# Writing out TensorE's program in the second attention of a two-layer transformer block

### What is the reference?

```python
q = proj(query, Wq, bq); k = proj(key, Wk, bk); v = proj(value, Wv, bv)
A = jnp.einsum('bhtd,bhsd->bhts', q, k)
Brel = jnp.einsum('bhtd,tsd->bhts', q, pos_k)
scores = (A + Brel) / math.sqrt(DK)
scores = jnp.where(m, neg, scores)
attn = jnp.where(m, 0.0, jax.nn.softmax(scores, axis=-1))
x = jnp.einsum('bhts,bhsd->bhtd', attn, v)
x = x + jnp.einsum('bhts,tsd->bhtd', attn, pos_v)
...
return x @ Wo.T + bo
```

### What does the change do?

In `phase_c`, TensorE's program calls its body sixteen times with constants in place of `slots`, which builds the loop. Waits then compare with constants, and no branch goes back. `slots` is still what all other engines of the phase use.

```diff
@@ -1711,7 +1711,9 @@
                     pe.wait_ge(m["pos_ready"], n + 1)
                     output(n)
 
-                slots(pe, body, tail)
+                for s in range(NS):
+                    body(s, s % 2, s == 0, s == NS - 1)
+                tail()
```

### What did one profiled run look like?

One profiled execution on the slowest core, in us unless ns is written; L12 is line 12 of the kernel. 1 busy time (PEld: TensorE's weight loads), 2 busy tenths in 40 slices (PEclk: granted clock), 3 DMA queues, 4 the chain that ended last, 5 costly groups with the idle time before them and its releaser, 6 DMA issues. The chain is left out here.

```text
span 1794.0 us, 54592 instructions
## 1 busy us (share of the span) xinstructions
PE 1420.9 (79%) x20654; PEld 1177.7 (66%) x20655; DVE 1220.6 (68%) x3797; ACT 773.8 (43%) x1433; POOL 437.4 (24%) x453
## 2 busy tenths in 40 slices
PE   5999998378999915777777787777787669999998
PEld 3777776378998914666666666666676546666665
DVE  4777777546666634777868787867776576666665
ACT  2555555223333313444444444444444334554443
POOL 1355454730000033333333333323330000000000
PEclk9999999689999957888988888888899769999999
DMA  2222221362222156555555464545552033333333
GB/s 83 72 70 77 78 69 46 108 76 67 69 68 70 56 109 116 98 99 95 104 94 102 90 105 93 105 85 103 92 102 58 2 100 121 120 106 106 106 120 104
DMA packets 145537, 158.96 MB, mean 89 GB/s; under 512 B 16500, under 2 KB 99444, under 8 KB 145224
## 3 DMA queue, kind: packets, MB, share of 16 engines
q1 hardware_dynamic: 127656, 132.89, 32.6%
q0 software_dynamic: 9248, 19.25, 4.8%
q10 hardware_dynamic: 8448, 4.20, 0.8%
HBM read 112.80 MB, written 43.45 MB: 87 GB/s over the span
## 5 line engine op out<-in xcount | busy, mean ns | idle before, releaser
L1535 PEld LDWEIGHTS c_bank<-c_q_ops,c_k_ops 96*128 96x128 bf16 x4096 | 128.1, 99 | 57.3 <-issue 45.7
L2046 PE MATMUL d_bank<-d_prod,d_w_f 128*128 128x512 f32 x320 | 164.8, 598 | 0.0
L1426 DVE TENSOR_TENSOR c_att<-c_bank,c_pos 32x64 f32<-32x64 f32 x512 | 127.9, 250 | 46.5 <-PE c_bank L1616 21.1
L1535 PE MATMUL c_bank<-c_q_ops,c_k_ops 96*128 96x16 bf16 x4096 | 129.9, 180 | 34.8 <-issue 34.7
L1269 ACT ACTIVATE c_sc<-c_bank 128x512 f32<-128x512 f32 x128 | 76.4, 597 | 182.4 <-PE c_bank L1544 181.6
L971 PE MATMUL e_bank<-w_w,e_hT 128*128 x1152 | 141.9, 277 | 0.2 <-DVE e_hT L928 0.2
L928 DVE TENSOR_SCALAR e_hT<-e_bank,w_b 128x256 f32<-128x256 f32 x288 | 119.3, 477 | 32.5 <-PE e_bank L48 32.5
L1834 ACT ACTIVATE d_hid<-d_bank 128x512 f32<-128x512 f32 x160 | 93.9, 596 | 108.3 <-PE d_bank L48 106.3
L46 PE MATMUL d_bank<-d_xT_h,d_w_h 128*128 128x512 f32 x192 | 137.1, 714 | 0.0
L971 PEld LDWEIGHTS e_bank<-w_w,e_hT 128*128 128x128 f32 x1152 | 136.4, 194 | 0.6 <-issue 0.6
L350 POOL DMA_INDIRECT x_slots<-a_xr,a_slot_i x128 | 125.9, 984 | 36.9 <-issue 35.0
(11 more groups left out here) (343 smaller groups left out, 3595.1 us busy)
## 6 DMA issues: line engine op xcount, KB each, us to landing
d_gate_rows<-d_gate_parts SPq DMA_DIRECT2D x128, 256.0 KB, 5.5
c_k_ops<-c_k_parts SPq DMA_DIRECT2D x96, 256.0 KB
c_q_ops<-c_q_parts SPq DMA_DIRECT2D x96, 128.0 KB, 3.6
e_xs<-x_slots SPq DMA_DIRECT2D x72, 128.0 KB, 2.1
y_slots<-e_y SPq DMA_DIRECT2D x72, 128.0 KB, 1.8
c_k_parts<-c_k_p SPq DMA_DIRECT2D x16, 512.0 KB
a_ctx_f<-in_ctxT SPq DMA_DIRECT2D x16, 256.0 KB, 2.9
x<-in_x SPq DMA_DIRECT2D x16, 256.0 KB, 3.1
```

The lines of the kernel that those rows point to most:

```text
L1426: ins = dve.tensor_tensor(att[k * SQ:(k + 1) * SQ, bs, t], out[:, k // 2, :, t], pos[u * SQ:(u + 1) * SQ, :, k, bs].rearrange("p t b -> p ...
L1535: pe.matmul(out[:, b // 2, h, :, b % 2], k_ops[:, par, h, bb * 2 * S:(bb + 1) * 2 * S], q_ops[:, par, h, bb // 2, t0:t0 + QT, bb % 2], sta ...
L2046: pe.matmul(ps_out[par][:], w_f[:, at:at + D], prod[:, b, :], start=u == 0, stop=u == UNITS - 1).then_inc(m["prod_free"], 1)
```

### How long did it take before?

| | before |
|---|---|
| median of three runs | 1810.46 us |
| profiled execution, its own time | 1795.95 us |
| span of the profiled execution | 1794.0 us |
| TensorE (PE) busy, matmuls | 1420.9 us, 79% |
| weight loads (PEld) | 1177.7 us, 66% |
| VectorE (DVE) | 1220.6 us, 68% |
| ScalarE (ACT) | 773.8 us, 43% |
| GpSimd (POOL) | 437.4 us, 24% |
| instruction queues (q8, q14) | 135 and 50 packets, 2.21 and 0.41 MB |

### Faster or slower?

The edit saved 0.9% of the run time.

The changed kernel takes 1792.37 us (median of 20 runs, 1782.15 to 1803.85) against 1808.8 us for the kernel before (20 runs, 1804.32 to 1816.85). That is 16.4 us or 0.9% less; the ratio is 0.991, with a 95% interval of 0.989 to 0.9931. The forecast was 1780 us.

A forecast was written before the change was run, and what follows sets the result against it. TensorE was taken to set the second attention's pace, by its matmuls and its standstills for instructions. Gains of 26 and 6 us, about 32 us, less 2 us given back, made 30 us: 1780 us, range 1757 to 1803 us.

The forecast's parts named there:

- the blocks behind the branch are 4.3 us longer because of it, six times, 26 us: Second attention, TensorE's loop: the block behind the backward branch takes 48.66 us, the next 44.36 us; this difference goes.
- 1.92 us ahead of the mask matmul: TensorE's standstill in the middle of the loop's body, read as the wait for the query operands to land; it stays.
- the twelve blocks gain 0.5 us each (6 us): Second attention: an estimated further gain for each of twelve blocks, 6 us, as a written-out block was shorter than the middle block.
- The block that the estimate leaned on: A written-out block before the change, 41.58 us, 2.8 us under the middle block; other engines were out of their loops too.
- 2 us would be given back as longer waits for VectorE: Second attention: 2 us taken off the sum of about 32 us, as TensorE would wait longer for VectorE.
- The way to the other side: Written-out instructions arrive no faster; TensorE stands still elsewhere, half a microsecond more per twelve blocks, 1816 us; slower by over 0.3%: 0.06.

### Why the forecast had the sign and about half of the size, and what it missed

The forecast was 30 us less, and 16.4 us were measured. The main cause of the gain is shown: TensorE's backward branch made it stand still for instructions that had not arrived. With the loop and its register waits kept, and only a prefetch hint added for TensorE's branch, the kernel took 1786.9 us against 1807.2 us, 20.3 us less. Writing TensorE's program out brought 16.4 us (1808.8 to 1792.4 us), so the removed branch is enough to account for all of it. The traces show the instructions arrive late: 3.75 us of standstill at the branch, with a packet of instructions that began 1.70 us behind the branch's start, and 135 packets of TensorE's instructions against 126 with the hint and 124 written out.

Point by point:

- That the blocks behind the branch are 4.3 us longer because of it, six times, 26 us: right in mechanism for the blocks behind the branch, and near in size to what came when the other engines' branches were out of the way too. With TensorE written out and a hint on VectorE's branch the kernel took 24.7 us less than before, and with every engine written out 28.3 us less. But the sixth time, the entry to the loop, shows nothing, and the trace has no branch there: ahead of the first looped block TensorE stood still for 5.81 us before and for 5.36 us after. Five times 4.3 us is 21.5 us, so that 26 came out near is in part luck.
- That 1.92 us ahead of the mask matmul is a wait for the query operands and stays: not borne out. After the change the standstill there was 0.90 us in one block and at or near nothing in most others. It also moved with the place of the program. TensorE's instructions arrived 256 at a time (128 matmuls with their weight loads between two standstills, 7 packets for a block of 1775 instructions), and the place where one such 256 ends and the next begins is called a step here. With every block of the written-out program begun 19 instructions ahead of a step, the standstill was there in ten of the fourteen blocks behind the first looped one, 1.10 to 2.18 us, and with the blocks begun at another place it was all but gone. That speaks for instructions and not for operands.
- That the twelve blocks gain 0.5 us each (6 us) from waits against constants: the blocks in the middle of the loop's body became 0.5 us shorter in the two traces (45.2 to 44.7 us), with 1775 instructions of TensorE in place of 1783 or 1784 but 7 packets as before; yet no time shows it as a gain of its own. The hinted loop, with all its register waits, took 1786.9 us, and the written-out program 1792.4 us; their intervals against the kernel before overlap (0.9811 to 0.99, and 0.989 to 0.9931), so which is faster stays open. The block that the estimate leaned on, 41.58 us long and written out in both kernels, took 46.52 us in the trace of after, so its length had been no measure of writing out.
- That 2 us would be given back as longer waits for VectorE: this is the step that failed. VectorE's own loop goes back at the same point of a block and costs it 2.7 to 3.0 us of standstill each time. While TensorE stood still there for longer, that cost nothing: a hint for VectorE's branch in the kernel before left it at 1813.5 us against 1808.2 us, ratio 1.002 (0.9997 to 1.0044). With TensorE written out the same hint took the time from 1792.4 to 1783.4 us, 8.9 us, and writing out all engines took it to 1778.9 us, 13.5 us. The give-back was thus some 9 to 14 us, where 2 were forecast; in the two traces TensorE's waits for VectorE rose by 15.9 us, from 100.1 to 116.0. The 26 us less 9 to 14 are 12 to 17 us, and the measured 16.4 us lie within that, without the 6 us for constants.
- The way to the other side, that a written-out program stands still elsewhere for as long: half right. The standstill in the position-value products grew from 39.4 to 63.2 us in the traces, but over the whole second attention the standstill for instructions fell from 126.2 to 102.2 us. With the steps placed so that two fall into these products in every block, the written-out kernel took 1811.8 us, and all the gain was gone; with them placed elsewhere it took 1795.5 us. So this way was real, and the layout that the change happened to get was not the bad one. That was luck, as the forecast did not look at the layout.

What stays open is the size of that last term in the change as it is: the loop had fixed places for its steps and the written-out program has moving ones, and no run separates the two at equal branches. The share of the clock stays open too: the mean granted clock over the runs was 0.892 before and 0.899 after. But the clock does not put the kernels in order. It was 0.896 with the hinted loop, at 1786.9 us, and 0.897 in the slower layout, at 1811.8 us.

### What carries over to other kernels?

Where several engines loop in step, each can have a branch cost at the same point, and removing the largest leaves the next one: here 3.75 us of standstill of TensorE, and behind it 2.99 us of VectorE. Read the other engines' timelines at that point, and take what the next one costs off the gain: here some 9 to 14 us. Before a program is written out for its branch, try a prefetch hint on the branch: here it brought 20.3 us against 16.4, with intervals that overlap, for a few lines. And in a written-out stretch of very short instructions, look for standstills exactly 256 instructions apart: between two placements of them lay 16.3 us here, 0.9%.

### What did the runs show of the hardware that was not expected?

- TensorE ran 128 matmuls of 32 columns with their weight loads in 1.4 us, and then stood still for up to 6.7 us for the next 256 instructions; in the layout with two steps in these products, the second cost 5.1 to 6.4 us in fourteen of fifteen blocks.
- Packets of TensorE's instructions took longer in data traffic: in the trace of after, sorted by the busy share of the 16 transfer engines during each packet between 716 and 1320 us, 1.15 us on average at under half busy (39 packets) and 1.57 us at over 80% (29 packets).
- A prefetch hint works on VectorE's branch as well: with TensorE written out, VectorE's instruction queue (q14) moved 26 packets in place of 50, and its 14.0 us of standstill ahead of the cast of the maxima went.
- Two placements of the same instructions differed by 16.3 us (1795.5 and 1811.8 us), though the faster one stood still for "issue" for longer in all, 129.7 against 122.3 us.
